# GpSimd sums the attention heads and adds the tokens; the sort's next piece moves ahead of the second norm

**Trace summary.** How to read it: one execution, slowest core, us unless ns; L and a number is a source line. 1 busy time by engine, 2 the same in 40 slices (tenths; PEclk the granted TensorE clock), 3 DMA queues, 4 the chain that set the end, 5 groups by cost and what they waited for, 6 DMA issues and landing times.

```text
span 671.3 us, 8007 instructions
## 1 busy us (share of the span) xinstructions
PE 477.7 (71%) x2439; PEld 337.0 (50%) x2439; DVE 502.0 (75%) x2137; ACT 183.8 (27%) x322; POOL 278.5 (41%) x260
## 2 busy tenths in 40 slices
PE   3387648778776978868769999099999969964000
PEld 3165436555554656555545666067766836624000
DVE  1689999999896779888959700999871177964797
ACT  2731323223243442515212100000000123442144
POOL 4442050330403010100007777787777777048720
PEclk9966687677899586867855555555555555555555
DMA  6200001000000000000002010000000111002011
GB/s 208 70 3 6 1 7 68 1 10 3 9 4 6 6 1 4 1 3 1 12 8 33 8 10 8 9 4 3 3 8 9 12 51 37 29 15 32 12 33 32
DMA packets 28998, 13.14 MB, mean 20 GB/s; under 512 B 22938, under 2 KB 26889, under 8 KB 28562
## 3 DMA queue, kind: packets, MB, share of 16 engines
q1 hardware_dynamic: 21586, 9.65, 5.5%
q0 software_dynamic: 7360, 2.89, 3.6%
HBM read 8.17 MB, written 5.02 MB: 20 GB/s over the span
## 4 chain that ended last, share of the span: by engine, by line
DVE 48%; PE 38%; ACT 4%; issue 3%; POOL 3%; DMA 2%; SPq 1%; DVEq 0%; ACTq 0%; POOLq 0%
PE ps L891 17%; PE ps L916 8%; PE ps L905 7%; DVE h L1186 4%; DVE nv L1184 3%; PE ps L797 3%; DVE key_a L1042 3%; POOL stat L482 3%; DVE ck L1239 3%; DVE key_a L1043 3%; DVE arena L1361 2%; DVE ck L1240 2%; DVE parts L1139 2%; DVE arena L1175 2%; DVE key_b L1042 2%
## 5 line engine op out<-in xcount | busy, mean ns | idle before, releaser
L530 POOL DMA_INDIRECT arena<-d_tab,si x132 | 129.6, 982 | 49.2 <-issue 40.0
L482 POOL TENSOR_TENSOR stat<-stat,half 128x4 f32<-128x4 f32 x24 | 32.3, 1347 | 257.6 <-DVE stat L1144 257.6
L891 PE MATMUL ps<-arena 128*128 128x128 bf16 x450 | 113.4, 432 | 18.0 <-DVE arena L1361 18.0
L797 PE MATMUL ps<-y_exp,arena 128*128 128x65 f32 x512 | 84.5, 335 | 40.1 <-DVE nv L1184 40.1
L891 PEld LDWEIGHTS ps<-arena 128*128 128x128 bf16 x450 | 78.2, 174 | 55.0 <-DVE arena L1361 18.2
L797 PEld LDWEIGHTS ps<-y_exp,arena 128*128 128x128 f32 x512 | 82.0, 251 | 45.6 <-DVE nv L1184 36.4
L571 ACT ACTIVATE arena<-ps 128x512 f32<-128x512 f32 (+2 forms) x65 | 36.7, 571 | 138.9 <-PE ps L905 93.9
L905 PE MATMUL ps<-arena,w_hid 65*128 65x512 f32 x64 | 58.7, 1079 | 5.4 <-ACT arena L571 5.4
L916 PEld LDWEIGHTS ps<-w_outp,arena 128*128 128x128 f32 x256 | 55.5, 331 | 13.8 <-ACT arena L571 13.6
L916 PE MATMUL ps<-w_outp,arena 128*128 128x64 f32 x256 | 56.6, 421 | 4.1 <-ACT arena L571 4.1
L1361 DVE TENSOR_SCALAR arena<-lb 128x128 bf16<-128x128 bf16 (+1 forms) x448 | 51.3, 223 | 6.8 <-PE ps L891 6.6
(11 more groups left out here) (283 smaller groups left out, 722.3 us busy)
## 6 DMA issues: line engine op xcount, KB each, us to landing
arena<-d_tab,si POOLq DMA_INDIRECT x132, 2.4
arena<-in_src SPq DMA_DIRECT2D x1, 1024.0 KB, 7.9
arena<-in_dst SPq DMA_DIRECT2D x1, 1024.0 KB, 9.9
d_blocks<-key_a SPq DMA_DIRECT2D x1, 1024.0 KB, 4.5
d_seg<-arena SPq DMA_DIRECT2D x2, 480.0 KB, 2.6
out<-h SPq DMA_DIRECT2D x2, 320.0 KB, 2.6
arena<-in_h_q,q_idx POOLq DMA_INDIRECT x32, 2.5
d_ad<-a_dst,i_start POOLq DMA_INDIRECT x32, 2.1
```

The lines of the kernel that those rows point to most:

```text
L482: pool.tensor_tensor(stat[:, 2, :], stat[:, 1, :], half[:, 0:TG], ALU.pow).then_inc(S("rstd_ready"), 1)
L530: pool.indirect_dma_start(out=rows[:, f, :], out_offset=None, in_=d_tab, in_offset=bass.IndirectOffsetOnAxis(si[:, f:f + 1], 0))\
L797: last = pe.matmul(ps[:, 2 + m, j * (D + 1):(j + 1) * (D + 1)], att[:, b % 2, j, m, :], vals[:, b % 4, h, :], start=True, stop=True)
L891: ins = pe.matmul(ps[:, bank_, 0:P], lo[:, f::n], hi[:, f::n], start=first and f == 0, stop=last and f == n - 1)
```

**Old kernel.**

| what | number |
|---|---|
| time, median of three | 675.55 us |
| profiled execution: its time, its span | 673.07 us, 671.3 us |
| VectorE busy | 502.0 us, 75% of the span |
| TensorE matmul busy | 477.7 us, 71% |
| GpSimd busy | 278.5 us, 41% |
| ScalarE busy | 183.8 us, 27% |
| VectorE, last batch's division | starts at 339.2 us |

**Reference program.**

```
h = tok_ref(x, outcomes, timestamps, ...)          # 32 x 128 tokens, 64 features, layernormed
# attention on layernorm(h): 8 heads, key width 32
keys, queries = elu(...) + 1, elu(...) + 1
node = causal_numerator / (causal_denominator + 1e-9)   # per head, 64 wide
out = einsum('hbsd,hde->bse', node, Wo)             # summed over the heads
h = h + out
h = h + ffn_ref(layernorm(h), ..., edge_index)      # 262,144 edges, softmax per target, 4 experts, top 2
```

**Change tried.** For each batch VectorE stops after the division, which it writes to one of two buffers instead of the one. GpSimd adds the heads pairwise (256, 128 and 64 columns) and then the tokens, in four dependent instructions, and signals `summed`. VectorE waits for the sums of batch b-2 before it writes the buffer of batch b, and for a group's last sums before the second norm. The next piece of the sort (`chunk`, or one `fill` in groups 1 to 3) is issued ahead of the second norm. GpSimd's sums stand in its queue among the inverse roots and the gathers of embeddings. The buffers lie in early space of `y_exp`, so ScalarE's first write of expert results waits for all sums.

```diff
+            def summed(b):
+                pool.wait_ge(S("av_read"), b + 1)
+                v = nv[:, b % 2]
+                pool.tensor_tensor(part_sum[:], v[:, 0], v[:, 1], ALU.add).then_inc(S("heads_added"), 1)
+                pool.wait_ge(S("heads_added"), 3 * b + 1)
+                pool.tensor_tensor(part_sum[:, 0:2], part_sum[:, 0:2], part_sum[:, 2:4], ALU.add).then_inc(S("heads_added"), 1)
+                pool.wait_ge(S("heads_added"), 3 * b + 2)
+                pool.tensor_tensor(h2[:, b, :], part_sum[:, 0], part_sum[:, 1], ALU.add).then_inc(S("heads_added"), 1)
+                pool.wait_ge(S("heads_added"), 3 * b + 3)
+                pool.tensor_tensor(h2[:, b, :], h2[:, b, :], h1[:, b, :], ALU.add).then_inc(S("summed"), 1)
...
                 if g:
+                    summed(TG * g - 1)
                     rsqrt()
...
                 if g < NG - 1:
                     rsqrt()
                     rsqrt()
+                summed(TG * g)
                 if g + 3 < NG:
                     embeddings(g + 3)
+                summed(TG * g + 1)
+                summed(TG * g + 2)
+            summed(NT - 1)
             rsqrt()
...
-                dve.tensor_tensor(nv[:], av[:, :, :, 0:D], tall(d1, D), ALU.mult).then_inc(S("av_read"), 1)
-                dve.wait_ge(S("av_read"), b + 1)
-                then(dve.tensor_reduce(h2[:, b, :], nv[:].rearrange("p m j e -> p e (m j)"), X, ALU.add))
-                own.did(TT(h2[:, b, :], h2[:, b, :], h1[:, b, :], ALU.add))
+                if b >= 2:
+                    dve.wait_ge(S("summed"), b - 1)
+                dve.tensor_tensor(nv[:, b % 2], av[:, :, :, 0:D], tall(d1, D), ALU.mult).then_inc(S("av_read"), 1)
 
             def second_norm(g):
-                own.settle()
+                dve.wait_ge(S("summed"), TG * g + TG)
                 normalise(h2[:, TG * g:TG * g + TG, :], x2[:], "x2_ready")
...
                     attended(TG * g - 1)
-                    second_norm(g - 1)
                 if g == SORTED_GROUP:
                     set_turns()
+
                 chunk(*piece(g, 0))
+                if 0 < g < SORTED_GROUP:
+                    fill(1)
+                if g:
+                    second_norm(g - 1)
                 if g < NG - 1:
                     token_part(g + 1)
```

More of the change, by code:

```diff
@@ L77 @@
 MASK_AT = 4 * H * (D + 1) + TG * 2 * D
+SUM_AT = MASK_AT + P // 2 + P
 ROWS_END = 4 * OH * SW // 2 + SW * ROW
@@ L206, in build @@
         below, eye2 = (early[:, a:a + P * n // 2].bitcast(BF16) for a, n in ((MASK_AT, 1), (MASK_AT + P // 2, 2)))
+        nv = early[:, SUM_AT:SUM_AT + 2 * H * D].rearrange("p (b m j e) -> p b m j e", b=2, m=2, j=4)
+        part_sum = early[:, SUM_AT + 2 * H * D:SUM_AT + 2 * H * D + 4 * D].rearrange("p (j e) -> p j e", j=4)
         xa = early[:, 4 * H * (D + 1):4 * H * (D + 1) + TG * 2 * D].rearrange("p (t n d) -> p t n d", t=TG, n=2)
@@ L249, in build @@
         q_f = sb("q_f", [P, NT])
-        nv = sb("nv", [P, 2, 4, D])
         att_den = sb("att_den", [P, 2, H])
@@ L664, in experts @@
                         act.wait_ge(S("av_out"), NT)
+                        act.wait_ge(S("summed"), NT)
                         act.wait_ge(S("y_out"), n + 1)
```

**Outcome.** Change in run time: +0.47%.

The changed kernel takes 677.36 us (median of 20 runs) against 674.14 us for the kernel before, timed beside it. The ratio is 1.0047, with a 95% interval of 1.0025 to 1.0069: no gain, rather a loss of some 3 us, where a gain of about 27 us was forecast. A ratio counts only the runs within 1.5% of the fastest of their kernel. The profiled execution took 675.92 us and has a span of 674.1 us.

The account below looks back on a forecast made before the run. VectorE was taken to bound the attention stage. About 39 us off it, less 4 us for product waits, 6 us for the sort's transposes and 1 to 3 us for last sums, left about 27 us: 648 us, range 636 to 663 us.

Parts of the forecast that it names:

- VectorE sets the pace: Attention stage: VectorE is busy 37.84 and 34.66 us in two 40 us windows, TensorE's matmuls 32.13 and 31.40.
- the removed reduction and addition were worth 40.1 us: Attention stage: 1028 ns and 225 ns leave VectorE for each of 32 batches, 40.1 us in all.
- the prediction's 39 us less 12 us: Attention stage: about 39 us off VectorE, less 4 for product waits, 6 for sort, 1 to 3 for last sums.
- GpSimd's additions are hidden by two buffers: Attention stage: even at 1347 ns per addition, 5.4 us per batch, two buffers hide them; four batches share roughly 40 us.
- The term for waits on TensorE's products: Attention stage: a shorter VectorE leaves TensorE's work nearer to the pace; 4 us taken off the gain.
- The term for the sort's transposes: Groups 5 to 7: the sort's transpose stands behind TensorE's product and token work; about 2 us each, 6 us.
- That for the last sums: Before the last norm: the last batch's sums are exposed, 1 to 3 us.
- what follows the stage is untouched: Behind the attention stage: the work stays untouched and starts earlier; no time charged.
- The way to a slower kernel that the prediction named: GpSimd additions of 3 us each, 12 us per batch, exceed the batch's 10 us; some 700 us; slower by over 1%: 0.04.

**Why the prediction was wrong.**

The prediction was a gain of some 27 us to 648 us; the change made the kernel 0.5% slower (677.36 us against 674.14 us, ratio 1.0047). The main cause is that the saved time was not VectorE's to keep: GpSimd's additions, put right behind each division, held VectorE's own two-input instructions, which became 19.8 us longer in all, and VectorE's waits grew by 21.6 us, 11.2 us of them for TensorE's products, 5.7 us for the new sums and 2.8 us for the sort's transposed pieces. Together that is 41.4 us, all of the 40.1 us taken out. With GpSimd's four additions per batch cut to one (seven of the eight heads are then left out) the kernel took 659.54 us, 16.7 us less than the change, and VectorE's instructions beside that addition were 2.8 us longer in all.

- That VectorE sets the pace and that the removed reduction and addition were worth 40.1 us fits the runs. With GpSimd's part cut to one 64-column addition per batch (seven heads left out) and the second norm in its old place, the attention stage of the profiled execution ended 25.6 us earlier than before (321.6 against 347.2 us): VectorE was busy for 36.2 us less in it and idle for 10.6 us more, close to the prediction's 39 us less 12 us. The whole kernel gained less surely: its four runs took 643.99 to 657.21 us, 16 to 29 us under the kernel before.
- That GpSimd's additions are hidden by two buffers was the step that failed. It asked only whether GpSimd is fast enough, and it is: 2.5 us per batch. It did not ask what those additions do to VectorE. That they leave VectorE's other instructions at their lengths was put in without a reason. A minimum or maximum over 128 x 128 elements behind a division took 685 ns in place of 286 ns, and VectorE's busy time fell by 20.3 us, not 40.1 us. Cutting the additions to one gave 16.7 us back. Replacing them by instructions of four columns that keep GpSimd busy for as long, 2.7 us per batch, gave 9.0 us back (6 to 12 us by the intervals), though VectorE waited longer for the sums. The hold is thus worth some 9 us of time; up to 8 us more belong to the sums' lateness and GpSimd's load, which these runs do not separate.
- The trace of the kernel before had a sign of it that was not used: while GpSimd filled one row of 4096 columns for 3.5 us, one VectorE scaling of 64 columns took 3644 ns in place of a median 310 ns. The prediction used this fill for its length alone. The scaling reads a single tile, so instructions with two inputs are not the only ones that GpSimd holds here.
- The term for waits on TensorE's products, 4 us, was too small: 11.2 us more (16.7 against 5.5 us). A shorter VectorE costs more than the 4 us even without the moved norm: with one addition per batch and the norm in its old place it waited 14.0 us for products in place of 5.5 us. Another part comes from the order, which the prediction charged with nothing on this path. The norm's transposes stand in TensorE's queue ahead of a batch's products, so a later norm holds those products: TensorE's wait for the norm rose from 13.4 to 32.6 us. The order alone, in the kernel before, raised VectorE's wait for products from 5.5 to 13.5 us and cost 9.2 us (ratio 1.0137).
- The term for the sort's transposes, 6 us, which no row showed, was too large: VectorE waited 2.8 us for those pieces. That for the last sums, 1 to 3 us, was of the right size (2.2 us at most), but VectorE waited for the sums in four groups, 5.7 us in all.
- That what follows the stage is untouched was nearly right: it took 327.2 us against 324.1 us. VectorE's idle time there, for which the profile names only "issue", is 11.2 us against 7.5 us. The three profiles of kernels in which VectorE still summed have 324.1 to 324.5 us there, with 7.2 to 7.6 us of this idle time; the five others, the change among them, have 11.0 to 11.4 us of it, and four of them take 327.2 to 327.6 us there, the fifth, with 6.0 us of waiting for gathered rows, 333.8 us. Why VectorE's shorter program issues later stays open.
- The way to a slower kernel that the prediction named, additions of 3 us each, did not happen.

The order was meant to hide the sums' arrival, and it did: with the second norm first VectorE waited 17.3 us for the sums in place of 5.7 us. But it paid with TensorE's wait, so that the two orders came out with overlapping intervals (1.0005 and 1.0047).

**What to carry to other kernels.**

In this kernel work moved from VectorE to GpSimd was not free for VectorE while VectorE ran instructions with two inputs from SBUF (19.8 of 40.1 us came back): price such a move by what GpSimd's instructions will run beside, not only by whether GpSimd keeps up. Look in the trace for VectorE instructions whose longest is far above their median, and see what GpSimd did then. Moving a piece ahead of another to hide a wait is a change of its own: follow the result that is now late to each engine that takes it in order.

**What was not expected of the hardware.**

- In this trace a hold lasts until the other engine's instruction ends: a VectorE instruction of 0.29 us that started 0.04 us behind a 256-column GpSimd addition took 0.83 us and ended 0.15 us after it. It goes the other way too: behind a VectorE instruction over 512 columns the 256-column addition took up to 1.10 us in place of 0.73 us, and beside ones over 1024 columns 1.63 to 1.70 us, which is how its mean became 885 ns.
- VectorE's reduction, with one input from SBUF, was not held: 1036 ns beside such additions, 1028 ns without.
- GpSimd's additions shrink less than their columns: the shortest of each size in the changed kernel took 0.72 us for 256 columns, 0.45 us for 128 and 0.32 us for 64. That is, as an estimate from these three, 0.18 us plus 2.1 ns per column. A power of four columns took 1.0 us at the median, and VectorE's instructions beside the powers and the one addition of that kernel became only 1.5 us longer in all.
